# Reordering a graph kernel's projection, ranking and joined preamble

**Trace summary.** How to read it: one execution, slowest core, us unless ns; L and a number is a source line. 1 busy time by engine, 2 the same in 40 slices (tenths; PEclk the granted TensorE clock), 3 DMA queues, 4 the chain that set the end, 5 groups by cost and what they waited for, 6 DMA issues and landing times. The chain is left out here.

```text
span 4164.7 us, 76617 instructions
## 1 busy us (share of the span) xinstructions
PE 3298.4 (79%) x17378; PEld 2203.3 (53%) x17379; DVE 2871.5 (69%) x5793; ACT 2095.9 (50%) x4438; POOL 1770.1 (43%) x1977
## 2 busy tenths in 40 slices
PE   7884247878878787788872788988886299999998
PEld 5663125555555554455551555555554166666666
DVE  5667749999999899999984667667674133333333
ACT  4555447887777787887761323323222133333333
POOL 0000647776777676666771133333333022222222
PEclk9996569999999999999996899999998699999999
DMA  2223234444445454445476121211211722222221
GB/s 82 72 88 117 65 91 120 122 124 118 123 120 125 120 124 113 121 122 116 120 119 167 27 61 47 71 52 55 67 40 36 240 33 33 33 33 33 33 33 28
DMA packets 383505, 358.70 MB, mean 86 GB/s; under 512 B 169267, under 2 KB 342965, under 8 KB 382948
## 3 DMA queue, kind: packets, MB, share of 16 engines
q1 hardware_dynamic: 297524, 178.07, 17.2%
q0 software_dynamic: 68944, 161.55, 16.3%
q10 hardware_dynamic: 16704, 15.45, 1.4%
HBM read 281.34 MB, written 73.61 MB: 85 GB/s over the span
## 5 line engine op out<-in xcount | busy, mean ns | idle before, releaser
L782 POOL DMA_INDIRECT g_got<-t_table,g_idx x896 | 1005.9, 1123 | 267.4 <-issue 248.4
L926 PE MATMUL g_acc_ps<-g_got,g_sel 128*128 128x260 f32 x1792 | 482.9, 417 | 183.0 <-DVE g_got L1371 139.8
L926 PEld LDWEIGHTS g_acc_ps<-g_got,g_sel 128*128 128x128 f32 x1792 | 361.4, 207 | 296.5 <-issue 230.2
L1314 DVE TENSOR_TENSOR_SCAN m_h<-m_decay,m_state,m_drive 128x448 f32<-128x448 f32 x448 | 504.2, 1167 | 10.5 <-issue 3.5
L2407 PE MATMUL e_h_ps<-e_w,e_xT 128*128 x848 | 400.7, 595 | 31.1 <-SPq L2357 30.7
L2430 PE MATMUL e_y_ps<-e_w,e_hT 128*128 x1696 | 383.8, 379 | 0.8 <-DVE e_y L2548 0.8
L865 PE MATMUL m_y_ps<-m_hc,m_ident 128*128 128x448 f32 x896 | 379.3, 545 | 1.0 <-DVE m_hc L1322 1.0
L2430 PEld LDWEIGHTS e_y_ps<-e_w,e_hT 128*128 128x128 f32 x1696 | 314.1, 190 | 39.6 <-issue 1.4
L2377 POOL COPY e_at<-e_who 128x1 int32 (+1 forms) x106 | 19.2, 181 | 666.4 <-ACT e_wy L2480 661.8
L1061 ACT ACTIVATE m_decay<-m_dt,m_a_neg 128x448 f32<-128x448 f32 x448 | 273.3, 659 | 48.6 <-issue 18.7
L2548 DVE TENSOR_TENSOR e_y<-e_y_ps,e_b 128x256 f32<-128x256 f32 x106 | 45.0, 425 | 324.5 <-PE e_y_ps L2430 324.5
(11 more groups left out here) (447 smaller groups left out, 7086.9 us busy)
## 6 DMA issues: line engine op xcount, KB each, us to landing
g_target<-in_targets SPq DMA_DIRECT2D x448, 128.0 KB
e_w<-in_ffn_W SPq DMA_DIRECT2D x16, 1024.0 KB, 10.0
g_got<-t_table,g_idx POOLq DMA_INDIRECT x896
e_rows<-t_xd ACTq DMA_DIRECT2D x106, 130.0 KB, 2.1
g_idx<-in_edges SPq DMA_DIRECT2D x448, 2.0 KB
t_table<-p_tab SPq DMA_DIRECT2D x14, 462.0 KB, 4.5
p_x<-in_xT SPq DMA_DIRECT2D x14, 448.0 KB, 5.0
t_xnT<-p_xn SPq DMA_DIRECT2D x14, 448.0 KB, 2.6
```

The costliest lines, as they stand in the source:

```text
L782: nc.gpsimd.indirect_dma_start(out=got[:, q, m, :], out_offset=None, in_=t["table"], in_offset=bass.IndirectOffsetOnAxis(ap=idx[:, q, m, 0 ...
L926: last = nc.tensor.matmul(acc_ps[:, b, 0:D + HEADS], sel[:, s % 2, b * PAIR + m, :], got[:, q, b * PAIR + m, 0:D + HEADS], start=(m == 0), ...
L1314: nc.vector.tensor_tensor_scan(h_t[:, k, :], decay[s % 2][:, k, :], drive[:, k, :], state[:, k, s:s + 1], ALU.mult, ALU.add).then_inc(scan ...
```

**Old kernel.**

| what | us |
|---|---|
| median of 3 runs (4153.17 to 4161.37) | 4156.77 |
| profiled execution, its span | 4166.57, 4164.7 |
| busy TensorE, VectorE, ScalarE, GpSimd | 3298.4, 2871.5, 2095.9, 1770.1 |
| start of the first comparison, start of the last group's ranks cast | 356.40, 494.26 |
| idle of ScalarE for comparison rows | 59.0 in 15 waits |
| last scatter of the ranking stage starts | 505.46 |
| joined stage: first load issued, first in-projection matmul, logarithm done | 516.74, 556.78, 586.55 |
| GpSimd's fourth quad's first gather, its split starts | 592.79, 600.27 |
| idle of TensorE ahead of the mean, for x | 8.4 in all, 8.43 of it before the first |

**Reference program.**

```python
xn = layernorm(x)                                  # 6250 x 256
# graph attention over 100000 edges
proj = (xn @ gat_w.T); s_src = sum(proj * a_src); s_tgt = sum(proj * a_tgt)
e = leaky_relu(s_src[src] + s_tgt[tgt], 0.2); exp_e = exp(e - max(e))
agg = segment_sum(proj[src] * exp_e / denom[tgt], tgt)
# state space branch over the nodes in order of degree
deg  = segment_sum(ones, src)
perm = argsort(deg + deg_noise, stable=True)
xc, z = split(xn[perm] @ in_proj_w.T)
xc = silu(causal_conv4(xc) + conv_b)
dt, B, C = softplus(xc @ x_proj[:, :16] @ dt_proj_w.T + b), ..., ...
h_t = exp(dt * A) * h_{t-1} + dt * xc * B;  y = h_t @ C + xc * D_param
y = (y * silu(z)) @ out_proj_w.T
# linear attention branch
K = elu(xn @ Wk) + 1;  v = xn @ Wv;  KV = sum over nodes of K v
# then mixing, two feed-forward nets and top-2 of 8 experts
```

**Patch.** In the projection, ScalarE's root moves from the end of the chunk to behind the last tile's v copy, and x is loaded two chunks ahead of its use instead of one. In the comparison, ScalarE sums three rows of four instead of two of three. In the joined stage's preamble, loads are put in another order, the table, score and code work is cut into pieces and interleaved with the first chunk's projections and convolution on TensorE, ScalarE and VectorE. In the joined loop the gated product of the chunk before moves from the end of step 0 to the middle of step 1. Left out of the diff is the declaration of the two new semaphores.

```diff
--- before.py
+++ after.py
@@ -165,7 +165,7 @@
         def by_act(i):
-            return i % 3 != 0
+            return i % 4 != 0
         by_act_upto = [sum(by_act(k) for k in range(i)) for i in range(NT + 1)]
         block = ctx.enter_context(nc.Block())
@@ -217,12 +217,13 @@
             sp.dma_start(valid[:], a["valid"]).then_inc(w_in, 16)
             sp.dma_start(ident[:], a["ident"]).then_inc(w_in, 16)
             sp.dma_start(noise[:], a["noise"]).then_inc(noise_in, 16)
+            sp.dma_start(x_c[1][:], halves(a["xT"])[:, :, CH:2 * CH]).then_inc(x_in[1], 16)
             def chunk(i, c, final):
                 g = i * 2 + c
-                if not final:
-                    sp.wait_ge(centred, START + g)
-                    sp.dma_start(x_c[1 - c][:], halves(a["xT"])[:, :, bass.ds((g + 1) * CH, CH)]).then_inc(x_in[1 - c], 16)
+                if not isinstance(g, int):
+                    sp.wait_ge(centred, START + g + 1)
+                    sp.dma_start(x_c[c][:], halves(a["xT"])[:, :, bass.ds((g + 2) * CH, CH)]).then_inc(x_in[c], 16)
                 sp.wait_ge(xn_ok, START + g + 1)
                 sp.dma_start(halves(t["xnT"])[:, :, bass.ds(g * CH, CH)], xn[c][:]).then_inc(xn_out, 16)
                 sp.wait_ge(rows_ok, START + 4 * g + 4)
@@ -389,14 +390,14 @@
                     nc.scalar.activation(kexp[:, j, :], kneg[:, j, :], ACT.Exp, scale=-1.0).then_inc(kexp_ok, 1)
                     act.wait_ge(v_mm, START + 4 * g + j + 1)
                     nc.scalar.activation(v_t[:, j, :, 0:P], v_ps[0:TT, 0:D].rearrange("p (h n) -> p h n", h=H2), ACT.Copy).then_inc(v_ok, 1)
+                    if j == TILES - 1 and not final:
+                        root(g + 1)
                     act.wait_ge(rows_mm, START + 4 * g + j + 1)
                     nc.scalar.activation(rows[:, j, :], rows_ps[0:TT, 0:D], ACT.Copy).then_inc(rows_ok, 1)
                     act.wait_ge(tab_mm[s], START + 2 * g + u + 1)
                     nc.scalar.activation(tab[:, j, :], tab_ps[0:TT, s, 0:ROW], ACT.Copy).then_inc(tab_ok[s], 1)
                     if j == 1 and not final:
                         square(g + 1, 1 - c)
-                if not final:
-                    root(g + 1)
             for c, (digit, part) in enumerate(((lo, low_i), (hi, src_i))):
                 act.wait_ge(part_ok, START + c + 1)
@@ -681,17 +682,19 @@
         def _(sp):
             with nc.allow_non_contiguous_dma(reason="one number per partition"):
                 sp.dma_start(last_i[:], a["dst"][:, EC - 1:EC]).then_inc(last_in, 16)
+            sp.dma_start(ident[:], a["ident"]).then_inc(ident_in, 16)
             sp.dma_start(score[:], t["table"].rearrange("(i p) f -> p i f", p=P)[:, :, D:ROW]).then_inc(score_in, 16)
-            sp.dma_start(below, a["below"]).then_inc(below_in, 16)
-            sp.dma_start(ident[:], a["ident"]).then_inc(below_in, 16)
             sp.dma_start(rows[:], t["xs"][0:CH, :].rearrange("(j p) f -> p j f", p=TT)).then_inc(rows_in, 16)
             loads = [(w_in[:], halves(a["in_projT"])), (w_dbc[:], halves(a["x_projT"])),
                      (w_dt[:], a["dt_projT"]), (w_out[:], halves(a["out_projT"])),
                      (vecs[:], halves(a["mamba_vecs"])), (a_log[:], halves(a["A_log"]))]
+            for dst, source in loads[:-1]:
+                sp.dma_start(dst, source).then_inc(w_ok, 16)
+            sp.dma_start(below, a["below"]).then_inc(below_in, 16)
             sp.dma_start(pick_f, a["pick"]).then_inc(pick_in, 16)
-            for dst, source in loads:
-                sp.dma_start(dst, source).then_inc(w_ok, 16)
-            sp.wait_ge(dve_set, START + TABLES)
+            for dst, source in loads[-1:]:
+                sp.dma_start(dst, source).then_inc(a_in, 16)
+            sp.wait_ge(dve_set, START + TABLES + 8)
             def chunk(g, c, first, final):
                 for s in range(STATES):
@@ -748,7 +751,7 @@
             nc.gpsimd.indirect_dma_start(out=dst_rows, out_offset=None, in_=a["dst"],
                                          in_offset=bass.IndirectOffsetOnAxis(ap=row_i[:, 0:1], axis=0)).then_inc(drows_in, 16)
             nc.gpsimd.memset(scratch[:, USED:], 0.0).then_inc(zeroed, 1)
-            pool.wait_ge(dve_set, START + TABLES)
+            pool.wait_ge(dve_set, START + TABLES + 8)
             pool.wait_ge(pick_ok, START + 1)
             nc.gpsimd.memset(scratch[:, 0:USED], 0.0).then_inc(zeroed, 1)
@@ -789,26 +792,37 @@
         @block.tensor
         def _(pe):
-            pe.wait_ge(below_in, START + 32)
...
+            def boundary():
+                pe.wait_ge(consts, START + 7)
+                pe.wait_ge(dve_set, START + 2)
...
+            def largest_score():
+                pe.wait_ge(dve_set, START + 4)
+                pe.wait_ge(ident_in, START + 16)
+                nc.tensor.transpose(acc_ps[0:8, 0, 0:P], top[:], ident[:]).then_inc(pe_set, 1)
+                pe.wait_ge(dve_set, START + 5)
+                nc.tensor.matmul(acc_ps[0:1, 1, 0:8], top8[:], ident[0:8, 0:8], start=True, stop=True).then_inc(pe_set, 1)
+
+            def spread_shift():
+                pe.wait_ge(dve_set, START + 10)
+                nc.tensor.matmul(acc_ps[:, 0, 0:1], ones[0:1, :], lift[:, 7:8], start=True, stop=True).then_inc(pe_set, 1)
+
+            def edge_bounds():
+                pe.wait_ge(dve_set, START + 13)
+                nc.tensor.matmul(acc_ps[0:NT, 1, 0:1], ident[0:NT + 1, 0:NT], edge_at[:, 1:2], start=True, stop=True)
+                nc.tensor.matmul(acc_ps[0:NT, 1, 1:2], ident[0:NT + 1, 1:NT + 1], edge_at[:, 1:2], start=True, stop=True).then_inc(pe_set, 1)
+
+            def slots_until():
+                pe.wait_ge(below_in, START + 16)
+                pe.wait_ge(dve_set, START + 18)
+                nc.tensor.matmul(acc_ps[0:NT, 0, 2:3], below[0:NT, 0:NT], first[:, 2:3], start=True, stop=True).then_inc(pe_set, 1)
+
+            def slot_table(c):
                 cols = slice(c * HS, (c + 1) * HS)
-                pe.wait_ge(dve_set, START + (15 if c == 0 else 17))
+                pe.wait_ge(dve_set, START + (23 if c == 0 else 25))
                 nc.tensor.matmul(acc_ps[0:1, 0, 0:HS], ones[0:NT, 0:1], at[:, cols], start=True, stop=True).then_inc(pe_set, 1)
                 nc.tensor.matmul(acc_ps[:, 1, 0:HS], tile_no, hot2[:, cols], start=True, stop=True).then_inc(pe_set, 1)
-            pe.wait_ge(dve_set, START + TABLES + 1)
-            nc.tensor.transpose(acc_ps[0:8, 0, 0:P], top[:], ident[:]).then_inc(pe_set, 1)
-            pe.wait_ge(dve_set, START + TABLES + 2)
-            nc.tensor.matmul(acc_ps[0:1, 1, 0:8], top8[:], ident[0:8, 0:8], start=True, stop=True).then_inc(pe_set, 1)
-            pe.wait_ge(dve_set, START + TABLES + 7)
-            nc.tensor.matmul(acc_ps[:, 0, 0:1], ones[0:1, :], lift[:, 7:8], start=True, stop=True).then_inc(pe_set, 1)
             def turn(g, p, outs=True):
@@ -961,12 +975,21 @@
                     elif not final:
                         spread_c(g + 1, 1 - c, 0)
-            pe.wait_ge(w_ok, START + 16 * 6)
+            boundary()
+            largest_score()
             for p in range(2):
                 turn(0, p, False)
-            for m in range(4):
-                in_proj(0, m)
+            spread_shift()
+            pe.wait_ge(w_ok, START + 16 * 5)
+            in_proj(0, 0)
+            in_proj(0, 1)
+            edge_bounds()
+            in_proj(0, 2)
+            slots_until()
+            in_proj(0, 3)
+            slot_table(0)
             x_proj(0, 0)
+            slot_table(1)
             for k in range(H2):
                 dt_proj(0, k)
             pe.wait_ge(pick_ok, START + 1)
@@ -1160,27 +1183,28 @@
                         if s == 13:
                             log_dt(g + 1)
-            act.wait_ge(pick_in, START + 16)
-            nc.scalar.activation(pick[:], pick_f, ACT.Copy).then_inc(pick_ok, 1)
-            act.wait_ge(w_ok, START + 16 * 6)
-            nc.scalar.activation(a_exp[:], a_log[:], ACT.Exp).then_inc(aexp_ok, 1)
-            act.wait_ge(aneg_ok, START + 1)
             act.wait_ge(state0, START + 2)
             for p in range(2):
                 turned(0, p)
             carry(0)
             for m in range(2):
                 conv_in(0, m)
+            act.wait_ge(w_ok, START + 16 * 5)
             for m in range(2):
                 gate(0, 0, m, False)
                 conv_out(0, 0, m, False)
             split_high(0, 0, False)
+            act.wait_ge(pick_in, START + 16)
+            nc.scalar.activation(pick[:], pick_f, ACT.Copy).then_inc(pick_ok, 1)
             for k in range(H2):
                 dt_in(0, k)
+            act.wait_ge(a_in, START + 16)
+            nc.scalar.activation(a_exp[:], a_log[:], ACT.Exp).then_inc(aexp_ok, 1)
             exp_dt(0)
             act.wait_ge(consts, START + 7)
             one_dt(0)
             log_dt(0)
+            act.wait_ge(aneg_ok, START + 1)
             act.wait_ge(dve_set, START + TABLES + 8)
```

(62 more changed lines are left out.)

**Forecast.** No single engine was taken to bound all four places; VectorE bounds the comparison. Projection 13, comparison 5, preamble 10 and loop 8 sum to 36 us, 4157 - 36 = 4121 us, range 4098 to 4143.

**Effect.** Faster: a run takes 0.65% less time than it did.

The changed kernel takes 4132.59 us (median of 6 runs, 4126.38 to 4134.23) against 4156.07 us (6 runs, 4146.23 to 4161.65): a recorded ratio of 0.9935, 95% interval 0.9922 to 0.9949, 27 us of 4156. (The ratios in this text are those recorded for each pair; the bare quotient of two medians can differ from them by 0.001, here 0.9944 or 23 us.) The two profiled executions lie further apart, 4164.7 and 4128.5 us of span, so single spans are read here by stage and the whole by ratios.

A forecast was written before the change was run, and what follows sets the result against it.

The forecast's parts named there:

- Projection, 13 us forecast: Projection chunk starts: earlier root brings xn about 1.1 us sooner into TensorE's 2.97 us pause; 13 chunks at 1.0 us.
- tile 1 of TensorE has slack there: Projection: table store leaves ScalarE 3.5 us later and its next chunk's first work waits, but TensorE's tile 1 has slack.
- late stores as the way to a slower kernel: Projection: late table store starts ScalarE 2 us late, 13 x 1.5 = 20 us lost, ending at 4173 us; slower with 0.02.
- Comparison, 5 us forecast: Comparison, VectorE the bound: four mid-sized rows change sides, freeing 6.7 us; ScalarE gets close to full, so 5 us.
- Joined preamble, 10 us forecast: Joined preamble: matmul chain and logarithm some 17 us earlier, GpSimd's clearing later; first drive about 594 instead of 604.81.
- Gated product, 8 us forecast: Joined loop: the product's 10.0 us of waits on the sums go away, about 8 us for good, VectorE nearly full.

**Why the prediction was right, and where it failed.**

The total was right in direction and inside the range: 4121 us were forecast, with 4098 to 4143, and 4132.59 were measured. The changed kernel is faster because of two of its four parts: the gated product moved from the end of step 0 to the middle of step 1 (alone 18 us faster) and the new preamble of the joined stage (alone 12 us faster). The new projection gave nothing, since what its earlier root won went into a new wait for a store; with a second buffer for the stores the kernel took 4104.69 us. The forecast of 13 us for the projection and of 8 for the product were off in opposite directions, so that the total came out inside the range was in part luck.

**Projection, 13 us forecast: the step that failed.** The prediction said that the table store would leave later, that ScalarE's next work waits for it, "but tile 1 of TensorE has slack there". The pause did shrink by 1.1 us per chunk. The chunk whose rows it gives is one in which TensorE ran its first tile at half clock (four matmuls in 2.04 us, granted clock 0.61 of full from 141.00 to 149.66 us). The kernel before at that chunk and two chunks later, when k of the first tile was made and when TensorE came to its second tile:

```profile
147.00 0.42 DVE L448 SCALAR_TENSOR_TENSOR p_k<-p_k_ps,p_kexp 112x256 f32<-112x256 f32 x1 [1.98 <-ACT p_kexp L389]
...
151.16 1.03 PE L286 MATMUL p_k_ps<-p_w_kv,p_xn 128*112 128x256 f32 x4
...
193.87 0.42 DVE L448 SCALAR_TENSOR_TENSOR p_k<-p_k_ps,p_kexp 112x256 f32<-112x256 f32 x1 [1.05 <-ACT p_kexp L389]
...
196.20 1.03 PE L286 MATMUL p_k_ps<-p_w_kv,p_xn 128*112 128x256 f32 x4
```

The slack was 3.7 us (147.42 to 151.16) in the chunk at half clock and 1.9 us (194.30 to 196.20) in the one at full clock. The new wait made ScalarE 3.3 us late (4.47 us behind TensorE instead of the 1.15 with a second buffer), which the first would have covered and the second does not. With the shorter pause the clock stayed up in most chunks, and ScalarE stood 5.28 us for the table store of the chunk before: 63.1 us in 12 waits. The root and the x loads alone, put into the kernel before, gave a ratio of 1.0007 (0.9994 to 1.0019). With a second buffer, so that the wait is gone, chunks ran in 20.04 us, exactly 1.10 under the 21.14 us of an undisturbed chunk before, and the kernel took 4104.69 us. From first to last xn a chunk took 22.9 us on average before, 22.5 in the changed kernel and 20.5 with the second buffer: of 2.4 us to be had, the wait took 2.0. The gain of the root was real and was turned into a new wait. The prediction even named late stores as the way to a slower kernel; it let ScalarE start 2 us late at a loss of 1.5 us per chunk, in a kernel slower with a chance of 0.02, and what came was that mechanism at 3.3 us late and a loss of 2.0 us per chunk, nearly as large as the gain.

**Comparison, 5 us forecast, 0.6 measured.** Taking four more sums to ScalarE brought the last ranks 2.6 us sooner (135.29 instead of 137.86 us after the first comparison), and not 5, as VectorE now waited 4.2 us for ScalarE's sums. Of the 2.6, 0.7 were left at the last scatter. VectorE was called the bound of the stage; of its end it was not. GpSimd, which scatters the rows, worked through its last 27 scatters with next to no wait for VectorE in both kernels, and they took 35.9 us from first start to last instead of 34.8. All 49 took 66.9 us instead of 62.0, and the timelines show where: the kernel before, two comparisons without a sum, then one with a sum, and GpSimd beside them:

```profile
423.46 4.72 DVE L487 TENSOR_SCALAR r_hits<-r_v_all,r_v_col 128x4096 bf16<-128x4096 f32 x2
...
424.20 4.10 POOL L204 DMA_INDIRECT t_xs<-r_xrows,r_rank_i  x1 [0.30 <-issue]
...
428.10 4.20 DVE L490 TENSOR_SCALAR_CACHE_REDUCE r_hits<-r_v_all,r_v_col 128x3840 bf16<-128x3840 f32 x1
...
428.60 0.97 POOL L204 DMA_INDIRECT t_xs<-r_xrows,r_rank_i  x1 [0.30 <-issue]
```

The scatter beside the two comparisons without a sum took 4.10 us and ended 0.12 us after them; beside the one with a sum a scatter took 0.97. All scatters of over 1.3 us, 8 before and 12 in the changed kernel, lie beside comparisons without a sum, and those that lie beside none took at most 1.08. So the part that took sums from VectorE, and by that made more of its comparisons ones without a sum, also made GpSimd's scatters longer: 62.0 to 62.1 us in all in the four kernels without it, 66.9 in the two with it. No run set this apart, and this part alone was not run. The stretch to the last ranks was 137.82 to 137.87 us in the four kernels without this part and 135.27 and 135.29 in the two with it.

**Joined preamble, 10 us forecast, 15.7 measured, 17.3 in the run with the preamble alone.** The mechanism was right: the matmul chain moved up, GpSimd's clearing fell behind the pick cast, and four quads of gathers set the first drive. Sizes were off. Counted from the stage's first load, the first in-projection matmul came 27.4 us sooner and the logarithm's end 22.7, where some 17 were forecast. The slot tables were done 35.4 us after that load and not 40.3 (557 on the clock of the kernel before), and the first drive came after 72.4 us and not 77.3 (594). Alone, the preamble made the kernel 12 us faster (0.9971, 0.9956 to 0.9985); in its profiled run the loop behind it was 4.8 us longer, which is no more than loops of the same code differ by.

**Gated product, 8 us forecast, 17 to 18 measured alone.** This is the largest share of the measured gain: the product moved to step 1, alone, made the kernel 18 us faster (0.9957, 0.9940 to 0.9973) and the loop 17.3 us shorter. The prediction took the waits ahead of the product (10.0 us) as all there was to win. But product and wait stood ahead of the next step's logits, on which ScalarE's exponentials and weights hang, so VectorE waited again further on; those waits for ScalarE's weights fell from 23.6 to 17.0 us. The term was mis-sized by half. The changed kernel's own loop is shorter by 27.5 us, 10 more than the product gave alone, and no run shows where those come from. Part may be spread between single profiles: three of them with the product at its old place have loops of 1610.97 to 1615.78 us, three with it at the new one 1583.49 to 1593.69, and the changed kernel's is the shortest of all.

**What nobody foretold: the mixing stage, 9.3 us slower** in the changed kernel's profile, 6.9 with the second buffer, 2.5, 1.5 and -0.4 with the preamble, the root and the product alone, though the diff doesn't touch it and each tile has the same instructions. Four tiles were compared. The windows of the first and the fourth, after and before (busy us of TensorE, weight loads, VectorE, ScalarE and GpSimd with counts, then TensorE's granted clock, DMA share, GB/s), of the changed kernel:

```profile
2377.04:2442.21 65.17, 55.86 (x226) 36.12 (x225) 44.84 (x131) 18.84 (x31) 24.11 (x27) 0.95 0.21 57
...
2571.10:2636.45 65.35, 56.17 (x226) 36.24 (x225) 44.82 (x131) 18.84 (x31) 24.07 (x27) 0.95 0.21 57
```

and of the kernel before:

```profile
2420.44:2484.90 64.46, 55.46 (x226) 35.86 (x225) 44.72 (x131) 18.81 (x31) 24.11 (x27) 0.97 0.21 58
...
2613.60:2676.55 62.95, 55.20 (x226) 35.84 (x225) 44.82 (x131) 18.83 (x31) 23.85 (x27) 0.97 0.22 59
```

In these two the granted clock is 0.95 instead of 0.97, and one of them takes 65.35 us instead of 62.95; the two between them have the same clock in both kernels (0.95 and 0.92) and the same time within 0.3 us. The differing clock goes with it, but no run set one against the other, so that it is the cause was not shown. The ratios of the three parts alone (0.9957, 0.9971 and 1.0007) multiply to 0.9935, the measured ratio, so nothing is missing there; but by their intervals that product is known only to some 11 us either way (an estimate), and the comparison's part is not among them.

**What to carry to other kernels.**

Before work is moved ahead of copies that feed a store, count the time from the last copy to the store's landing against the place where the next pass waits for that store; with one buffer the store becomes the new pace of the loop, and a second buffer was worth about 30 us here. A wait that stands at the head of a pass also holds work that touches neither tile. Read slack from a stretch in the clock state that the changed kernel will have. A product that waits on a slow sum costs more than its own wait when it stands ahead of what another engine is waiting for; put it behind that, and count also the waits further on. Where two engines pass work on, the one that ends the stage is the one that has no idle time at its end, not the one that is busiest over it; and look whether what is taken from the busy engine changes the other's pace.

**What the hardware showed that was not expected.**

The same pause of TensorE did not always bring the same clock. In the kernel before, the first four matmuls of the chunk at 143.98 us took 2.04 us behind a pause of 2.97 us; two chunks later they took 1.11 us behind the same pause:

```profile
191.78 1.11 PE L286 MATMUL p_k_ps<-p_w_kv,p_xn 128*112 128x256 f32 x4 [2.97 <-DVE p_xn L429]
```

The granted clock was 0.61 of full from 141.00 to 149.66 us, a mix of the 1.2 and 2.4 GHz levels, and 1.00 from 189.00 to 195.00, and the chunk periods were 23.9 and 21.14 us. Which it is differs from run to run, and this moves the start of the comparison among kernels with the same projection from 355.11 to 359.44 us. With the pause at 1.86 us there were still slow ones (four matmuls in 2.04 us at 108.28 in the run with the second buffer), but fewer: 2 of 14 chunks at 2.04 us in the changed kernel (and 2 at 1.56 or 1.57), 7 of 14 before. The Trainium skill, TensorE: Matmul & The Clock Gate, What's actually happening, says of the slow phase at a kernel's start that it is "run-variable", so that one kernel shows different numbers of slow matmuls from run to run. In the middle of a kernel the traces here agree: three profiles with the same projection have 7, 7 and 9 of 14 chunks that begin at 2.04 us or more.

The scatters beside VectorE's comparisons are told above: about 1 us alone or beside a comparison with its sum, up to 4.10 us beside those without.

A store of 462 KB took 4.5 us from issue to landing before, and 4.7 us (138.94 to 143.68, where the engine that waited for it went on) with the row store, the load of x and the store of xn close around it, at a DMA share of 0.97 from 139.20 to 145.10 us. The loads of x took 6.2 us in the changed kernel (5.0 before). The Trainium skill, DMA: Bandwidth & Descriptors, Anatomy of one DMA — SWDGE (gpsimd) path, fits another issue path, transfers issued from GpSimd, with 2.0 us and 436 KB per us, by which 462 KB would be an estimated 3.1 us; the measured 4.5 decides here.
